# Causal mask of the second score pass: from a TensorE product to a GpSimd select

## The chip, the cores and the metric

The kernel runs on one core of one Trainium2 chip. Its time is the device time of one execution in microseconds (us): the median of three runs is 2180.38 us, the lowest 2177.42, the highest 2181.18. The engines are named as in the profile: PE is TensorE's matmul and PEld its weight load, DVE is VectorE, ACT is ScalarE, POOL is GpSimd, SP is SyncE, which here only issues DMAs.

## The reference

The program is a residual stack of four layers over x of shape 4 x 512 x 256. Each layer adds an attention over a context and then a feed-forward part. The change touches the feed-forward part of the third layer, and of it only the causal attention at its head. For each of 4 batches, 16 heads of 16 columns:

```
wei = einsum("bhtf,bhsf->bhts", q, k) * d ** (-0.5)
wei = where(tril(ones((t, t))), wei, -inf)
attn = einsum("bhts,bhsf->bhtf", softmax(wei, axis=-1), v)
```

A query sees its own key and earlier ones. Then y = x + layernorm(attn), a router picks 2 of 8 experts per token, and the experts follow in later stages.

## The kernel before, in words

`causal_phase` (L1939) is one stage of the program. It returns the results of the layer before to x (steps `return` and `restore`), adds the local attention of the third layer (steps whose names begin with l), normalises, makes q, k and v, does the causal attention, and ends with the layer norm, the router and the expert tables (steps whose names begin with p). It does so for 4 batches in one stream: while batch j is in attention, batch j + 1 is prepared and batch j - 1 is finished.

The order is written out by hand. `Order.put` gives every step a slot, a number; `close` sorts all steps by slot, and every engine walks the same sorted list and does its own share of each step, in that order. Batch j begins at slot 64 j. One slot holds one `max` step and, 24 slots behind it, one `score` step. An engine that waits for a semaphore in one step holds up all its later steps.

The attention goes over the keys twice. Step `max`, for one head and one tile of 128 queries: PE multiplies queries by all keys up to the tile (L2191) and adds the mask `later` by a product with the identity (L2193), into one of 2 banks; DVE takes the row maximum (L2431). Four heads form a group; when its 16 maxima are there they are split in two, turned by PE, copied by ACT and carried by a DMA into two extra rows of the queries (`turn`, L2338).

Step `score`, for one head and one tile of 128 keys: PE multiplies the keys by the queries from that tile on, less the maxima (L2214), and adds the mask `before` on the diagonal 128 x 128 tile by a second product with the identity (L2216); this goes into one of 3 banks. ACT takes the exponential into one of 8 slots of `probs` (L2346). Step `value`, for four heads at once: PE multiplies the four `probs` tiles by the values (L2227). Before, it waits for the exponentials of its four scores.

The slots of these steps are what the prediction counts with. For batch j, score s lies at slot 64 j + 24.1 + s and value v at 64 j + 31.2 + 4 v; value v needs the scores up to number 4 v + 3, so the last that it needs lies 4.1 slots ahead of it.

POOL's steps in this stage, with the slots for batch j counted from 64 j: the three splits of k and q into bf16 parts (`ksplit` at -26.7 and -20.7, `qsplit` at -23.7 and -17.7; four instructions each, L2509 to L2515, each half of the batch); three inverse roots (`lroot` at -79.9, `root` at -46.9, `proot` at 95.2; 18 small instructions each, each waiting for the one before, L2519 to L2529); the gathers of the layer before (`return`, eight indirect DMAs per batch, from slot -114 on in steps of 4 for batches 2 and 3, L751); `pshift` at 80 (L2572), `pgain` at 103.6 and 105.1 (L2551, L2552); and `pscatter` at 130, eight indirect DMAs into the expert table (L2578). DVE's `restore` steps add the gathered rows to x (L759).

`before` is made at the start of the stage by a memset and an affine select on POOL (L2501, L2502).

Of the kernel before, what the change touches and what calls it, by code (L numbers as in the profile page):

```python
# [10 lines left out]
F32 = mybir.dt.float32  # L11
BF16 = mybir.dt.bfloat16
I32 = mybir.dt.int32
U32 = mybir.dt.uint32
ALU = mybir.AluOpType
# [3 lines left out]
P = 128  # L19
B, S, D = 4, 512, 256  # L20
NT = S // P
DC = D // P
H, DK = 16, 16
HG = 4
# [8 lines left out]
LOWEST = -3.0e38  # L33
# [1387 lines left out]
class Order:  # L1421
# [23 lines left out]
    def upto(self, kind, job=0, n=0):  # L1445

        return self.number[(kind, job, n)] + 1
# [491 lines left out]
def causal_phase(nc, m, loc, w, weights, tokens, table, results):  # L1939
# [11 lines left out]
    HALF = H // DC  # L1951
    RH = 3
    SLOTS = 8
    AT_MAX = DK * len(PAIRS)
    DEEP = AT_MAX + 2
# [3 lines left out]
    order = Order()  # L1959
    for j in range(B):  # L1960
# [55 lines left out]
        for c in range(DC):  # L2016
# [11 lines left out]
    STEPS, upto = order.steps, order.upto  # L2028

    sems = ("step gstep masked fixed lstated lrooted lapplied lturned lnt_out lscored lread lshifted lexped lweighed lturned2 "  # L2030
            "lal_out louted ltanhed ladded stated rooted applied turned_n nt_out kmul kout ksplit krest krow0 krow1 qmul "
            "qout qsplit qrest qrow0 qrow1 vmul vout scored1 maxed maxdone turned turn_out mrow scored2 exped valued o_out "
            "selected divided pstated prooted papplied pshifted pnormed pcopied pturned pnt_out plogged plread pdiff pexped ppicked pranked prread "
            "ptargeted scattered restored vset got0 got1 got2 got3")
    bufs = (("qs", [P, RH, HALF, S], BF16), ("ks", [P, RH, HALF, S], BF16), ("v", [P, 2, NT, H, HP], F32),
            ("qf", [P, S], F32), ("kf", [P, S], F32), ("qp", [P, 3, S], BF16), ("kp", [P, 3, S], BF16),
            ("probs", [P, SLOTS, S], F32), ("ot", [P, 2, S], F32), ("mx", [P, 2, NT, HG], F32),
            ("mp", [P, NT, 2, HG], BF16), ("mt", [2 * HG, 2, S], BF16), ("recip", [P, NT, HG], F32),
            ("later", [P, P], BF16), ("before", [P, P], BF16), ("got", [P, 2, 2, D], F32),
            ("sc", [P, NT, NW], F32), ("ltop", [P, NT], F32),  # L2040
            ("sums", [P, NT], F32), ("ex", [P, NT, NW], F32), ("al", [P, NT, NW + 1], F32), ("alt", [NW + 1, S], F32),
            ("shift", [P, NT], F32), ("lshift", [P, NT], F32), ("lrs", [P, NT], F32), ("pshift", [P, NT], F32),
# [11 lines left out]
    with Stage(nc, "causal", sems, bufs, True) as (block, k):  # L2054
# [12 lines left out]
        def half(j, c):  # L2067
            return (2 * j + c) % RH
# [39 lines left out]
        def _(pe):  # L2108
# [7 lines left out]
            for kind, j, n in STEPS:  # L2116
# [60 lines left out]
                elif kind == "max":  # L2177
                    g, t, i = n // (HG * NT), n // HG % NT, n % HG
                    h = g * HG + i
                    c = h // HALF  # L2180
                    if n % (UNITS // DC) == 0:
                        if j == 0 and c == 0:
                            pe.wait_ge(k["fixed"], 16)
                            pe.wait_ge(k["masked"], 2)
                        pe.wait_ge(krow[c], ROWS_EACH * (j + 1))
                        pe.wait_ge(qrow[c], ROWS_EACH * (j + 1))
                    u = order.number[(kind, j, n)]
                    if u >= 2:
                        pe.wait_ge(k["maxed"], u - 1)
                    wide = first_width(n)  # L2190
                    nc.tensor.matmul(m.ps[:, u % 2, 0:wide], k["qs"][0:AT_MAX, half(j, c), h % HALF, t * P:(t + 1) * P],  # L2191
                                     k["ks"][0:AT_MAX, half(j, c), h % HALF, 0:wide], start=True, stop=False)
                    nc.tensor.matmul(m.ps[:, u % 2, t * P:wide], m.ident_b[:], k["later"][:], start=False, stop=True)\  # L2193
                        .then_inc(k["scored1"], 1)
                elif kind == "turn":
                    pe.wait_ge(k["maxdone"], upto("split_max", j, n))
                    bank = take_bank(kind, j, n)
                    for t in range(NT):
                        ins = nc.tensor.matmul(bank[0:2 * HG, t * P:(t + 1) * P],
                                               k["mp"][:, t].rearrange("p a j -> p (a j)"), m.ident_b[:],  # L2200
                                               start=True, stop=True)
                    ins.then_inc(k["turned"], 1)
                elif kind == "score":
                    g, t, i = n // (HG * NT), n // HG % NT, n % HG
                    h = g * HG + i
                    c = h // HALF
                    if n % (HG * NT) == 0:
                        pe.wait_ge(k["mrow"], 16 * upto("turn", j, g))
                    u = order.number[(kind, j, n)]
                    if u >= SCORES:  # L2210
                        pe.wait_ge(k["exped"], u - SCORES + 1)
                    q0 = t * P
                    bank = m.ps[:, BANK_P + u % SCORES, :]
                    nc.tensor.matmul(bank[:, q0:S], k["ks"][0:DEEP, half(j, c), h % HALF, q0:q0 + P],  # L2214
                                     k["qs"][0:DEEP, half(j, c), h % HALF, q0:S], start=True, stop=False)
                    nc.tensor.matmul(bank[:, q0:q0 + P], m.ident_b[:], k["before"][:], start=False, stop=True)\  # L2216
                        .then_inc(k["scored2"], 1)
                elif kind == "value":
                    g, t = n // NT, n % NT
                    if n == 0:  # L2220
                        pe.wait_ge(k["vout"], upto("v", j, DC - 1))
                    pe.wait_ge(k["exped"], upto("score", j, HG * n + HG - 1))
                    u = order.number[(kind, j, n)]
                    if t == 0 and u:
                        pe.wait_ge(k["o_out"], u // NT)
                    for i in range(HG):
                        ins = nc.tensor.matmul(m.ps[HP * i:HP * (i + 1), BANK_O, t * P:S],  # L2227
                                               k["v"][:, j % 2, t, g * HG + i, :], k["probs"][:, (HG * u + i) % SLOTS, t * P:S],
                                               start=(t == 0), stop=(t == NT - 1))
                    ins.then_inc(k["valued"], 1)  # L2230
                elif kind == "select":
                    pe.wait_ge(k["o_out"], upto(kind, j, n))
                    bank = take_bank(kind, j, n)
                    for t in range(NT):
                        ins = nc.tensor.transpose(bank[:, t * P:(t + 1) * P], k["ot"][:, n % 2, t * P:(t + 1) * P],
                                                  m.ident[:])
                    ins.then_inc(k["selected"], 1)
                elif kind == "pturn":
                    pe.wait_ge(k["pnormed"], 2 * (j + 1))
                    bank = take_bank(kind, j, n)  # L2240
                    for t in range(NT):
                        ins = nc.tensor.transpose(bank[:, t * P:(t + 1) * P], m.ys[:, j, t, n * P:(n + 1) * P], m.ident[:])
                    ins.then_inc(k["pturned"], 1)
                elif kind == "plogit":
                    pe.wait_ge(k["pnt_out"], upto("pturn", j, DC - 1))
                    bank = take_bank(kind, j, n)
                    for t in range(NT):
                        for c in range(DC):
                            ins = nc.tensor.matmul(bank[:, t * E2:(t + 1) * E2], turned_rows[:, c, t * P:(t + 1) * P],
                                                   weights.gate2[:, c, :], start=(c == 0), stop=(c == DC - 1))  # L2250
                    ins.then_inc(k["plogged"], 1)
                elif kind == "prank":
                    pe.wait_ge(k["ppicked"], j + 1)
                    bank = take_bank(kind, j, n)
                    blocks = NT + 1
                    nc.tensor.matmul(bank[:, 0:blocks * E2], m.earlier[:], k["taken"][:].rearrange("p t e -> p (t e)"),
                                     start=True, stop=False)
                    for back in range(1, blocks):
                        ins = nc.tensor.matmul(bank[:, back * E2:blocks * E2], m.ones[:],
                                               k["taken"][:, 0:blocks - back].rearrange("p t e -> p (t e)"),  # L2260
                                               start=False, stop=(back == blocks - 1))
                    ins.then_inc(k["pranked"], 1)
# [235 lines left out]
        def _(pool):  # L2498
            g = nc.gpsimd
            link = linker(pool, k["gstep"])  # L2500
            link(g.memset(k["before"][:], 0.0))  # L2501
            g.affine_select(out=k["before"][:], in_=k["before"][:], compare_op=ALU.is_ge, fill=LOWEST, base=0,  # L2502
                            pattern=[[1, P]], channel_multiplier=-1).then_inc(k["masked"], 1)
            link(g.memset(k["v"][:], 0.0))
            g.memset(k["v"][:, :, :, :, DK:DK + 1], 1.0).then_inc(k["vset"], 1)

# [24 lines left out]
            for kind, j, n in STEPS:  # L2531
# [31 lines left out]
                elif kind == "qsplit":  # L2563
                    pool.wait_ge(k["qout"], upto("qout", j, n))
                    if j + n:
                        pool.wait_ge(qrow[1 - n], ROWS_EACH * (j + n))
                    split(j, n, k["qf"], k["qp"], k["qsplit"], k["qrest"], kind)
                elif kind == "pshift":
                    pool.wait_ge(k["turned_n"], upto("turn_n", j, DC - 1))
                    for h in range(2):  # L2570
# [241 lines left out]
```

## Time and profile before

| what | before |
|---|---|
| median of the runs | 2180.38 us |
| the profiled execution | 2191.36 us |
| its span | 2189.7 us |
| granted TensorE clock over the span | 0.862 |
| PE busy / PEld busy | 1618.2 / 993.5 us |
| DVE / ACT / POOL busy | 904.5 / 740.8 / 709.3 us |

The profiled execution is 11 us longer than the median of the runs, and 1.7 us longer than its own span. Shares of busy time over the whole span mix many stages; the stage of the change runs from about 957 us to 1340 us of the span, and its score steps from 984 us to 1299 us. A row of a timeline gives the start in us, the duration in us, the engine, the line, the operation, what it writes and reads, and in brackets how long its engine had been idle and what ended that. The granted clock is 1.00 where TensorE runs at 2.4 GHz and 0.50 where it runs at 1.2 GHz.

### The profile page before, as it was taken

Reading aid. Unit: us, or ns where it says so; the run is one execution under the profiler, and the core shown is the slowest. Engines: PE = TensorE matmul, PEld = TensorE weight load, DVE = VectorE, ACT = ScalarE, POOL = GpSimd, SP = SyncE. Lnnn points to the kernel's source line nnn. Section 1 sums busy time; section 2 is a strip of 40 time slices with the busy share of each in tenths; the row PEclk is TensorE's granted clock in tenths of the full one; section 3 lists DMA queues with packets and bytes.
Section 4 is the critical chain, followed back from the end, with each engine's and each line's share of the span. In section 5 each row is a group of like instructions: output and inputs, shape, how many; then the busy total and the mean of one; then the engine's idle time right before and its main releaser. Section 6 shows DMA issues by size and latency. Waiting matters only on the chain. (4 is left out here: it accounts for less than half of the span.)

```text
span 2189.7 us, 25883 instructions
## 1 busy us (share of the span) xinstructions
PE 1618.2 (74%) x8296; PEld 993.5 (45%) x8296; DVE 904.5 (41%) x2416; ACT 740.8 (34%) x1314; POOL 709.3 (32%) x1238
## 2 busy tenths in 40 slices
PE   5898989899996686457777861999999422336993
PEld 3333323333334374233444431888888312324772
DVE  3466666666564643224554641011101455530011
ACT  2365665566563042114445550222222000001110
POOL 3533454443202453335154443222120122204202
PEclk8899999999997798568998995999999655557997
DMA  5633132323205244053251300656655000105432
GB/s 163 91 50 53 31 45 45 50 40 46 45 1 159 13 131 110 24 59 56 33 76 16 55 11 29 213 182 200 195 177 172 25 29 29 30 10 159 137 121 84
DMA packets 155045, 174.78 MB, mean 80 GB/s; under 512 B 30632, under 2 KB 138717, under 8 KB 154913
## 3 DMA queue, kind: packets, MB, share of 16 engines
q1 hardware_dynamic: 138113, 145.13, 28.1%
q0 software_dynamic: 14208, 25.53, 4.9%
q10 hardware_dynamic: 2592, 2.49, 0.4%
q8 instruction: 68, 1.11, 0.2%
q14 instruction: 64, 0.52, 0.1%
HBM read 111.00 MB, written 23.36 MB: 61 GB/s over the span
## 5 line engine op out<-in xcount | busy, mean ns | idle before, releaser
L1830 DVE TENSOR_REDUCE ctxat_mx<-banks 128x1 f32<-128x512 f32 x512 | 333.8, 686 | 190.8 <-PE banks L1608 190.1
L1778 ACT ACTIVATE ctxat_probs<-banks 128x1024 f32<-128x1024 f32 x256 | 261.0, 1024 | 172.4 <-PE banks L1629 167.5
L1079 ACT ACTIVATE mx_hidden<-banks,mx_b 128x256 f32<-128x256 f32 (+1 forms) x248 | 121.0, 488 | 447.9 <-PE banks L1054 447.9
L1066 PE MATMUL banks<-mx_w,mx_hidden 128*128 128x256 f32 (+1 forms) x1120 | 251.2, 382 | 4.0 <-ACT mx_hidden L1079 1.2
L1054 PE MATMUL banks<-mx_xt,mx_w 128*128 128x256 f32 (+1 forms) x992 | 239.3, 400 | 9.2 <-DMA mx_b<-in_m_b 9.2
L1066 PEld LDWEIGHTS banks<-mx_w,mx_hidden 128*128 128x128 f32 (+1 forms) x1120 | 202.8, 184 | 46.1 <-ACT mx_hidden L1079 10.1
L1054 PEld LDWEIGHTS banks<-mx_xt,mx_w 128*128 128x128 f32 x992 | 191.3, 194 | 52.4 <-issue 14.5
L1608 PE MATMUL banks<-ctxat_ks,ctxat_qs 99*128 99x512 bf16 x512 | 189.2, 388 | 30.2 <-DVE ctxat_mx L1830 25.7
L2431 DVE TENSOR_REDUCE causal_mx<-banks 128x1 f32<-128x128 f32 (+3 forms) x256 | 119.5, 488 | 150.7 <-PE banks L2193 148.0
L987 POOL DMA_INDIRECT mx_xg<-tokens,mx_ids x70 | 68.7, 982 | 273.1 <-PE banks L1040 226.1
L1629 PE MATMUL banks<-ctxat_qs,ctxat_ks 101*128 101x512 bf16 x512 | 153.7, 382 | 0.6 <-ACT ctxat_probs L1778 0.5
L2346 ACT ACTIVATE causal_probs<-banks 128x512 f32<-128x512 f32 (+3 forms) x256 | 105.0, 437 | 123.2 <-PE banks L2216 111.1
L1608 PEld LDWEIGHTS banks<-ctxat_ks,ctxat_qs 99*128 99x128 bf16 x512 | 49.3, 96 | 203.5 <-DVE ctxat_mx L1830 146.9
L1643 PE MATMUL banks<-ctxat_probs,ctxat_v 128*32 128x512 f32 x1024 | 137.3, 608 | 0.4 <-ACT ctxat_probs L1778 0.4
L1088 DVE COPY mx_xt<-banks 128x512 f32<-128x512 f32 (+1 forms) x31 | 22.5, 726 | 266.7 <-PE banks L1040 266.7
L1099 DVE TENSOR_TENSOR mx_res<-banks,mx_b 128x256 f32<-128x256 f32 (+1 forms) x70 | 29.7, 424 | 232.0 <-PE banks L1066 232.0
L125 PE MATMUL banks<-ident,n 128*128 128x128 f32 x64 | 15.7, 428 | 144.9 <-DVE n L116 144.9
L2191 PE MATMUL banks<-causal_ks,causal_qs 96*128 96x128 bf16 (+3 forms) x256 | 83.9, 330 | 45.6 <-DVE causal_mx L2431 43.9
L2214 PE MATMUL banks<-causal_qs,causal_ks 98*128 98x512 bf16 (+3 forms) x256 | 81.4, 322 | 14.9 <-DMA causal_qs<-causal_mt 10.3
L125 PEld LDWEIGHTS banks<-ident,n 128*128 128x128 f32 x64 | 12.3, 218 | 147.5 <-DVE n L116 147.2
L1907 POOL TENSOR_SCALAR ctxat_mp<-ctxat_mx 128x16 bf16<-128x16 f32 x32 | 8.2, 257 | 218.9 <-DVE ctxat_mx L1830 218.8
L1629 PEld LDWEIGHTS banks<-ctxat_qs,ctxat_ks 101*128 101x128 bf16 x512 | 49.8, 99 | 57.4 <-issue 21.5
(517 smaller groups left out, 2670.8 us busy)
## 6 DMA issues: line engine op xcount, KB each, us to landing
mx_w<-in_m_w SPq DMA_DIRECT2D x62, 1024.0 KB, 5.2
ctxat_ks<-ctxat_kp SPq DMA_DIRECT2D x96, 128.0 KB
ctxat_qs<-ctxat_qp SPq DMA_DIRECT2D x96, 128.0 KB, 4.5
results<-mx_res SPq DMA_DIRECT2D x62, 128.0 KB, 1.7
causal_ks<-causal_kp SPq DMA_DIRECT2D x48, 128.0 KB, 4.5
causal_qs<-causal_qp SPq DMA_DIRECT2D x48, 128.0 KB, 5.4
results<-expert_res SPq DMA_DIRECT2D x46, 128.0 KB, 2.1
mx_b<-in_m_b SPq DMA_DIRECT2D x31, 128.0 KB, 7.1
```

The lines of the kernel that those rows point to most:

```text
L1054: ins = nc.tensor.matmul(m.ps[:, 2 + n % 4, 0:rows], k["w1"][:, i % 2, c, f * P:(f + 1) * P], k["xt"][:, i % 2, c, :], start=(c == 0), sto ...
L1066: ins = nc.tensor.matmul(m.ps[0:tiles[t], 6 + u % 2, 0:D], k["hidden"][:, i % 2, f, starts[t]:starts[t] + tiles[t]], k["w2"][:, i % 2, f, ...
L1079: nc.scalar.activation(k["hidden"][:, i % 2, f, :], m.ps[:, 2 + n % 4, 0:rows], ACT.Relu, bias=k["b1"][:, i % 2, f:f + 1]).then_inc(k["rel ...
L1608: nc.tensor.matmul(m.ps[:, u % 2, :], k["qs"][0:ROW_MAX, half(j, c), h % HALF, t * P:(t + 1) * P], k["ks"][0:ROW_MAX, half(j, c), h % HALF ...
L1629: ins = nc.tensor.matmul(m.ps[:, BANK_P + 2 * (u % 2) + a, :], k["ks"][0:ROWS, half(j, c), h % HALF, t * P:(t + 1) * P], k["qs"][0:ROWS, h ...
L1643: ins = nc.tensor.matmul(m.ps[HP * i:HP * (i + 1), BANK_O, :], k["v"][:, j % 2, t, g * HG + i, :], k["probs"][:, (2 * u + i // 2) % 4, i % ...
L1778: nc.scalar.activation(k["probs"][:, u % 4, :, :], m.ps[:, at:at + 2, :], ACT.Exp)\
L1830: v.tensor_reduce(k["mx"][:, g % 2, n // HG % NT, n % HG:n % HG + 1], m.ps[:, u % 2, :], AX_X, ALU.max)\
L2191: nc.tensor.matmul(m.ps[:, u % 2, 0:wide], k["qs"][0:AT_MAX, half(j, c), h % HALF, t * P:(t + 1) * P], k["ks"][0:AT_MAX, half(j, c), h % H ...
L2214: nc.tensor.matmul(bank[:, q0:S], k["ks"][0:DEEP, half(j, c), h % HALF, q0:q0 + P], k["qs"][0:DEEP, half(j, c), h % HALF, q0:S], start=Tru ...
L2346: nc.scalar.activation(k["probs"][:, u % SLOTS, q0:S], m.ps[:, BANK_P + u % SCORES, q0:S], ACT.Exp)\
L2431: v.tensor_reduce(k["mx"][:, g % 2, n // HG % NT, n % HG:n % HG + 1], m.ps[:, u % 2, 0:first_width(n)], AX_X, ALU.max).then_inc(k["maxed"], 1)
```

## The change

The score step's second product (L2216) goes; the first one now ends the accumulation and signals. The memset and the affine select that made `before` go with it. In its place POOL gets a share in every `score` step: it waits until ACT has written the exponential, and overwrites, in the diagonal 128 x 128 tile of `probs`, the entries of later keys with 0. It signals a new semaphore, `chosen`, and the value step waits for `chosen` instead of `exped`. ACT's wait for a free slot of `probs` and PE's wait for a free bank are unchanged. The select is placed in POOL's list at the slot of its score.

```diff
@@ tensor, max
-                            pe.wait_ge(k["masked"], 2)
+                            pe.wait_ge(k["masked"], 1)
@@ tensor, score
-                                     k["qs"][0:DEEP, half(j, c), h % HALF, q0:S], start=True, stop=False)
-                    nc.tensor.matmul(bank[:, q0:q0 + P], m.ident_b[:], k["before"][:], start=False, stop=True)\
+                                     k["qs"][0:DEEP, half(j, c), h % HALF, q0:S], start=True, stop=True)\
                         .then_inc(k["scored2"], 1)
@@ tensor, value
-                    pe.wait_ge(k["exped"], upto("score", j, HG * n + HG - 1))
+                    pe.wait_ge(k["chosen"], upto("score", j, HG * n + HG - 1))
@@ gpsimd, before the steps
-            link(g.memset(k["before"][:], 0.0))
-            g.affine_select(out=k["before"][:], in_=k["before"][:], compare_op=ALU.is_ge, fill=LOWEST, base=0,
-                            pattern=[[1, P]], channel_multiplier=-1).then_inc(k["masked"], 1)
@@ gpsimd, steps
+                elif kind == "score":
+                    u = order.number[(kind, j, n)]
+                    pool.wait_ge(k["exped"], u + 1)
+                    q0 = n // HG % NT * P
+                    probs = k["probs"][:, u % SLOTS, q0:q0 + P]
+                    g.affine_select(out=probs, in_=probs, compare_op=ALU.is_ge, fill=0.0, base=0, pattern=[[1, P]],
+                                    channel_multiplier=-1).then_inc(k["chosen"], 1)
```

## Rows read from the trace of the kernel before

**Rows 1.** Groups by line, 985-1299 us: count, busy us, mean ns, idle.
```profile
L2216 PE MATMUL banks<-causal_before,ident_b 128*128 128x128 bf16 x256 | 58.2, 229 | 0.0
...
L2431 DVE TENSOR_REDUCE causal_mx<-banks 128x1 f32<-128x384 f32 (+3 forms) x232 | 109.5, 493 | 98.1 <-PE banks L2193 95.5
```

**Rows 2.** Waits, 985 to 1299 us: us in total, times, longest us.
```profile
ACT causal_probs L2346 <- PE banks L2216: 111.1, 90, 11.3
...
PE banks L2191 <- DVE causal_mx L2431: 37.7, 20, 8.7
...
DVE xs L759 <- DMA causal_got<-results,pair_rows: 27.7, 5, 7.8
...
PE banks L2214 <- DMA causal_qs<-causal_mt: 10.3, 2, 9.3
```

**Rows 3.** Windows: length, busy of PE, PEld, DVE, ACT, POOL, then PEclk.
```profile
985.00:1299.00 314.00, 248.54 (x1917) 137.76 (x1915) 165.93 (x462) 153.72 (x363) 132.12 (x240) 0.90 0.28 43
...
1196.00:1217.00 21.00, 20.79 (x150) 11.75 (x148) 9.89 (x22) 13.14 (x32) 19.00 (x20) 1.00 0.58 76
```

**Rows 4.** Timeline of PE, a mask product and what follows: start, duration us.
```profile
1230.16 0.22 PE L2216 MATMUL banks<-causal_before,ident_b 128*128 128x128 bf16 x1
1230.22 0.27 PE L2191 MATMUL banks<-causal_ks,causal_qs 96*128 96x256 bf16 x1
```

**Rows 5.** Groups of POOL by line: the 128x128 affine selects of the kernel.
```profile
L1397 POOL TENSOR_SCALAR_AFFINE_SELECT ident<-ident 128x128 f32<-128x128 f32 x1 | 0.3, 287 | 0.0
...
L1405 POOL TENSOR_SCALAR_AFFINE_SELECT later<-later 128x128 f32<-128x128 f32 x1 | 0.5, 534 | 0.0
...
L2502 POOL TENSOR_SCALAR_AFFINE_SELECT causal_before<-causal_before 128x128 bf16<-128x128 bf16 x1 | 0.3, 295 | 0.2 <-POOL causal_before L2501 0.2
```

**Rows 6.** Timeline of DVE at 13 us, beside L1405.
```profile
13.85 0.68 DVE L1371 TENSOR_TENSOR const_dparts<-const_drest,const_dparts 4x512 bf16<-4x512 f32 x1
```

**Rows 7.** Timeline of POOL, the steps that later scores would queue behind.
```profile
1111.89 1.01 POOL L751 DMA_INDIRECT causal_got<-results,pair_rows  x1 [0.15 <-issue]
...
1146.70 1.08 POOL L2578 DMA_INDIRECT table<-token_ids,causal_targets  x1 [18.78 <-DVE causal_targets L2495]
...
1179.62 0.19 POOL L2519 COPY causal_var<-causal_mv 128x4 f32<-128x4 f32 x1 [20.34 <-DVE causal_mv L2383]
...
1196.25 0.61 POOL L2509 CAST causal_kp<-causal_kf 128x512 bf16<-128x512 f32 x1 [0.65 <-ACT causal_kf L2312]
...
1215.14 1.17 POOL L2515 TENSOR_TENSOR causal_qp<-causal_qf,causal_qp 128x512 bf16<-128x512 f32 x1
...
1229.58 1.08 POOL L2578 DMA_INDIRECT table<-token_ids,causal_targets  x1 [13.26 <-DVE causal_targets L2495]
...
1238.57 0.96 POOL L2578 DMA_INDIRECT table<-token_ids,causal_targets  x1 [0.30 <-issue]
...
1257.59 0.19 POOL L2519 COPY causal_var<-causal_pmv 128x4 f32<-128x4 f32 x1 [15.55 <-DVE causal_pmv L2383]
...
1262.52 0.23 POOL L2529 TENSOR_SCALAR causal_pshift<-causal_pshift 128x4 f32<-128x4 f32 x1
...
1288.39 1.08 POOL L2578 DMA_INDIRECT table<-token_ids,causal_targets  x1 [19.25 <-DVE causal_targets L2495]
```

**Rows 8.** Timeline of PE: first product of five value steps.
```profile
1181.37 0.42 PE L2227 MATMUL banks<-causal_probs,causal_v 128*32 128x256 f32 x4
...
1213.61 0.85 PE L2227 MATMUL banks<-causal_probs,causal_v 128*32 128x384 f32 x8
...
1231.50 0.42 PE L2227 MATMUL banks<-causal_probs,causal_v 128*32 128x256 f32 x4
...
1261.52 0.64 PE L2227 MATMUL banks<-causal_probs,causal_v 128*32 128x256 f32 x8
...
1289.72 0.42 PE L2227 MATMUL banks<-causal_probs,causal_v 128*32 128x256 f32 x4
```

**Rows 9.** Windows, one of five stretches just after PE stood over 5 us.
```profile
1024.50:1030.50 6.00, 6.00 (x21) 3.11 (x22) 3.54 (x13) 0.49 (x1) 1.39 (x4) 0.50 0.01 4
```

More of the change, by code:

```diff
@@ L2031, in causal_phase @@
             "lal_out louted ltanhed ladded stated rooted applied turned_n nt_out kmul kout ksplit krest krow0 krow1 qmul "
-            "qout qsplit qrest qrow0 qrow1 vmul vout scored1 maxed maxdone turned turn_out mrow scored2 exped valued o_out "
+            "qout qsplit qrest qrow0 qrow1 vmul vout scored1 maxed maxdone turned turn_out mrow scored2 exped chosen valued o_out "
             "selected divided pstated prooted papplied pshifted pnormed pcopied pturned pnt_out plogged plread pdiff pexped ppicked pranked prread "
@@ L2038, in causal_phase @@
             ("mp", [P, NT, 2, HG], BF16), ("mt", [2 * HG, 2, S], BF16), ("recip", [P, NT, HG], F32),
-            ("later", [P, P], BF16), ("before", [P, P], BF16), ("got", [P, 2, 2, D], F32),
+            ("later", [P, P], BF16), ("got", [P, 2, 2, D], F32),
             ("sc", [P, NT, NW], F32), ("ltop", [P, NT], F32),
```

## The prediction

> **What bounds the kernel now.** I read the page first for the clock and the busy shares, then only the stretch in which score steps run. The waits of that stretch say who is late: ACT stands 111.1 us for the very product that is to go, PE stands 37.7 us for DVE, and DVE 27.7 us for gathers of the layer before, in five long waits [rows 2]. The windows say how full the engines are: of 314 us PE is busy 248.5, at a mean clock of 0.90, DVE 165.9 and POOL 132.1 [rows 3]. So PE sets the pace of the stage, with short halts, and POOL has room on average. But POOL's room is not spread evenly: the timeline of POOL shows holds of 5 to 20 us in which it does one thing after another [rows 7], and in the stretch from 1196 to 1217 us it is busy 19.0 of 21 us while PE is busy 20.8 at full clock [rows 3]. Today nothing in the attention waits for POOL there; POOL works for later batches. After the change each value step waits for POOL.
>
> **What goes.** 256 products of 128 columns [rows 1]. Their mean duration of 229 ns is not their price, because products overlap: the next product starts 0.06 us after a mask product at full clock [rows 4], and at half clock twice that. So 256 x 0.06 = 15 us at the least and 31 us at the most; at the stage's clock of 0.90 (a fifth of the time at half) 256 x (0.8 x 0.06 + 0.2 x 0.12) = 18 us. It shows only where PE is last, 79% of the stretch by its busy share: 14 us. About 3 us of that fall in the five slots in front of some nine halts on POOL (9 x 5 x 0.07), where PE only comes earlier to a wait. I take 11 us. The weight loads of these products lie under the product ahead of them, and I count none. The memset and select at the stage's start go too: 0.3 us for the select [rows 5], once.
>
> **What comes.** 256 selects on POOL, 128 x 128 in f32. The trace has three of that size: 287 ns, 295 ns and 534 ns [rows 5]. I take 0.29, because two of three agree. Between two small instructions that wait for each other POOL loses some 0.08 us: a root's 18 instructions take 5.16 us from the first to the end of the last (1257.59 to 1262.75), and the two shown last 0.19 and 0.23, say 0.2 each [rows 7]: 5.16 / 18 - 0.2. So 0.37 us a select, 0.61 at worst. In all 95 us, which with 132 leaves POOL idle a quarter of the stretch. Where POOL keeps up, the selects cost nothing: a value step has 4.1 slots of lead on its last score, at 314 / 256 = 1.2 us a slot about 5 us, against 0.4 us. The cover is gone where POOL stands in a hold longer than this lead. PE then stands at the value step, and with it the maxima, DVE and ACT, because PE takes its steps in order.
>
> **The holds, one by one.** For each: when POOL is through, plus the selects between it and the value step at 0.37 us, against the time at which PE took that value step before [rows 8].
> - `pscatter` of batch 1 (slot 194): eight indirect DMAs from 1229.58 to 1239.53 [rows 7]. Two selects (194.1, 195.1) follow, then value 10 of batch 2 (199.2): 1240.27 against 1231.50. Late by 8.8 us.
> - `pscatter` of batch 2 (slot 258) starts at 1288.39 and takes the same 9.95 us [rows 7]: 1298.34 + 0.74 = 1299.08, against 1289.72 for value 10 of batch 3. Late by 9.4 us.
> - `root` of batch 3 (145.1): it starts when DVE has the moments, at 1179.62 [rows 7], and takes 5.16 us; with two selects 1185.52, against 1181.37 for value 14 of batch 1 (151.2). Late by 4.1 us.
> - The splits and gains from slot 165.3 to 174.3: six steps from 1196.25 to 1216.31 [rows 7]. Ten selects now lie among them (3.7 us), and six ahead of them (2.2 us), of which 0.65 us fits in POOL's idle time. POOL is through at 1221.6; value 5 of batch 2 (179.2) stood at 1213.61. Late by 8.0 us.
> - `proot` of batch 2 (223.2): through at 1262.75 [rows 7], four selects more, 1264.2, against 1261.52 for value 2 of batch 3. Late by 2.7 us.
> - Smaller ones of the same kind, `lroot` of batch 3, `pgain` of batch 2 and `pshift` of batch 3: each at most like the last, so 0 to 8 us; I take 3.
> - Gathers: PE already stands for POOL where DVE waits for a gathered tile [rows 2]. The gather at 1111.89 [rows 7] gets ten selects ahead of it since the `proot` before (3.7 us); the last gather of batch 2 gets four (1.5 us). Together 5.2 us, from nothing (if DVE comes later anyway) to 8.5 us at the dear price.
>
> This makes 41 us. Two further holds I count as covered. `pscatter` of batch 0 starts at 1146.70 [rows 7], but PE stands in the same place up to 9.3 us for the rows of maxima that a DMA brings [rows 2]. `root` of batch 2 lies where PE stands for DVE, which waits for a gather. If the DMA of the maxima comes quickly next time, some 6 us are to be added.
>
> **The clock.** After a long halt PE runs at half clock: in the stretch after one, 0.50 for 6.0 us, with PE busy throughout [rows 9]. Four of the new halts are that long or nearly. Five us at half clock lose at most 2.5 us each, 10 in all, nothing if PE isn't last there; I take 6. Against it, DVE and ACT catch up during a halt and the next slots find no waits: eight halts at 0 to 1 us, I take 3.
>
> **The sum.** +41 for the holds, +6 for the clock, -3 for catching up, -11 for the products: +33 us. The profiled execution of 2191.36 us becomes 2224. The median of the runs is 11 us shorter than that execution; the same 33 us on 2180.4 give 2213.
>
> **The rivals.**
> - The holds are covered. If PE finds other waits at the same places, as at 1146.70, the change keeps its gain. For it: two holds are covered already. Against it: the large holds fall where PE is almost full (20.8 of 21 us) and stands for nothing. Were all covered but the second `pscatter`, after which no maxima are left to do, the sum is 9 - 18 = -9 us or better, down to -18: 2162 to 2171, about 2167. It decides from the point where the late holds add up to less than the 11 to 18 us of the products, that is if three quarters of my 41 us are not seen.
> - The balance comes out near nothing: the products are worth 31 us and a third of the holds is covered: 41 x 0.67 + 3 - 31 = 0, so 2180.
> - The selects are slow. The one of 534 ns [rows 5] ran beside a DVE operation on two SBUF operands that began at 13.85 [rows 6]; the one for `ident`, of the same size, took 287. At 0.61 us a select, the 0.24 us more count 2 + 2 + 2 + 16 + 4 times in the holds (6.2 us), 14 times in the gathers (3.4) and in the smaller ones (about 3): +13, so 2226. Against it: of DVE's 165.9 us in the stretch 109.5 are maxima read from PSUM [rows 1]. The Trainium skill (SBUF — State Buffer, "Who interferes with whom") says that a VectorE instruction with two SBUF inputs and a GpSimd instruction that reads SBUF shut each other out, and that `tensor_reduce` never does. By that rule the rival is met only beside the few two-operand steps, and my 0.29 holds nearly everywhere; rows 5 and 6 agree with its first half, and no row here shows the second.
>
> **The numbers.** My own case, slower by 15 to 60 us, gets 0.78; slow selects 0.10; near nothing 0.05; covered holds 0.07. About 0.2%, 4.4 us, is what a measurement of this kernel can tell from no change. Slower by more than that 0.88, within it 0.05, faster 0.07. The range: at the low end the products at 31 us instead of an effective 11 (-20) and no clock loss (-6) leave 7, so 2188; I set 2190. At the high end the dear select (+13), the uncovered scatter (+6), the full clock loss (+4) and the smaller holds at their most (+5) make 61, of which not all come together; I set 2240.
>
> **What would show it.** In the profile after, the group of L2216 is gone, and POOL has a group of 256 selects of about 0.29 us. Value steps (L2227) wait for POOL, in about ten long waits and not in many short ones: near 9 us each behind `pscatter` of batches 1 and 2, near 8 in sum in the splits of batch 3, 3 to 5 behind roots. ACT's waits for PE change their releaser but keep or grow their sum. The granted clock of the stage falls below 0.90. I am wrong if PE's waits for POOL add up to less than 20 us, if they are short and spread over all slots (then the lead is too small and the price per slot is another), if selects take over 0.4 us, or if the time lies under 2185.

## The result and the profile after

The median after is 2220.23 us (2215.17 to 2220.61) against 2180.57 us before in the same rounds: a ratio of 1.0179, with an interval of 1.0162 to 1.0197. The change makes the kernel about 40 us slower. The prediction said 2213 us in a range of 2190 to 2240.

The page of the kernel after, its span and the busy times of the engines (share of the span, instructions):

```profile
span 2213.1 us, 25624 instructions
...
PE 1621.3 (73%) x8040; PEld 984.0 (44%) x8040; DVE 906.5 (41%) x2416; ACT 739.2 (33%) x1314; POOL 775.7 (35%) x1492
```

PE has 256 products fewer and is busy 3 us longer than before (1618.2). POOL has 66 us more. The profiled execution after took 2215.17 us, that of before 2191.36, which lay 11 us above its median. That of after lies 5 us below its own median. So the profiles stand only 24 us apart, the medians 40. From the start of the first exponential of the score steps to the start of the last one 313.3 us pass before (985.2 to 1298.5) and 347.8 us after (981.1 to 1328.9): 34.5 us more, in the stage of the change. The first value step comes 4.3 us earlier after than before, and past the last one some 7 us of the lag shrink again; I read the 11 us as lying in those other stretches, but did not locate them.

Groups of the page of after, the select and the value step (busy us, mean ns of one, then idle time ahead):

```profile
L2569 POOL TENSOR_SCALAR_AFFINE_SELECT causal_probs<-causal_probs 128x128 f32<-128x128 f32 x256 | 70.8, 295 | 112.0 <-ACT causal_probs L2345 109.6
...
L2226 PE MATMUL banks<-causal_probs,causal_v 128*32 128x128 f32 (+3 forms) x512 | 55.9, 514 | 44.9 <-POOL causal_probs L2569 44.8
```

The select costs 295 ns, as the small rows of before said [rows 5]. PE's value step (L2227 before, L2226 now) stands 44.8 us for POOL, for which it never stood before. The waits of after over the score steps, from 985 to 1330 us, answer to [rows 2]:

```profile
ACT causal_probs L2345 <- PE banks L2214: 137.2, 97, 11.4
...
PE banks L2226 <- POOL causal_probs L2569: 44.8, 12, 9.5
PE banks L2191 <- DVE causal_mx L2430: 31.3, 24, 8.6
DVE xs L759 <- DMA causal_got<-results,pair_rows: 29.2, 6, 7.6
```

ACT has a new releaser and waits longer (111.1 before). Twelve waits for POOL come in; PE's wait for DVE falls by 6.4 us and its wait for the DMA of the maxima from 10.3 to 3.5 us, because the new halts stand in the same places. That leaves 44.8 - 6.4 - 6.8 = 31.6 us. The timeline of PE after shows the seven long ones:

```profile
1072.31 1.08 PE L2226 MATMUL banks<-causal_probs,causal_v 128*32 128x256 f32 x8 [5.41 <-POOL causal_probs L2569]
...
1156.54 1.08 PE L2226 MATMUL banks<-causal_probs,causal_v 128*32 128x256 f32 x8 [5.97 <-POOL causal_probs L2569]
...
1184.14 1.08 PE L2226 MATMUL banks<-causal_probs,causal_v 128*32 128x256 f32 x8 [4.14 <-POOL causal_probs L2569]
...
1215.27 1.93 PE L2226 MATMUL banks<-causal_probs,causal_v 128*32 128x512 f32 x8 [4.28 <-POOL causal_probs L2569]
...
1251.21 1.08 PE L2226 MATMUL banks<-causal_probs,causal_v 128*32 128x256 f32 x8 [8.76 <-POOL causal_probs L2569]
...
1279.81 1.08 PE L2226 MATMUL banks<-causal_probs,causal_v 128*32 128x256 f32 x8 [2.34 <-POOL causal_probs L2569]
...
1317.69 1.08 PE L2226 MATMUL banks<-causal_probs,causal_v 128*32 128x256 f32 x8 [9.46 <-POOL causal_probs L2569]
```

These are the value steps that the prediction named, two of them as covered, and in the splits the halt comes one value step earlier: 1215.27 is value 4 of batch 2, not value 5. What POOL does meanwhile, its timeline says, here for the halt that ends at 1251.21 (the `pscatter` step is L2581 now, L2578 before [rows 7]):

```profile
1240.66 1.09 POOL L2581 DMA_INDIRECT table<-token_ids,causal_targets  x1 [0.82 <-DVE causal_targets L2494]
...
1249.64 0.96 POOL L2581 DMA_INDIRECT table<-token_ids,causal_targets  x1 [0.31 <-issue]
1250.62 1.50 POOL L2569 TENSOR_SCALAR_AFFINE_SELECT causal_probs<-causal_probs 128x128 f32<-128x128 f32 x6
```

Eight indirect DMAs hold POOL from 1240.66 to 1250.6; then six selects that had piled up run in 1.50 us, 0.25 us each. PE goes on after the second. The windows of after give PE's busy time and the clock, first for all score steps, then for the 6 us at the end of the last long halt and behind it (columns as in [rows 3]):

```profile
981.00:1329.00 348.00, 253.40 (x1649) 128.42 (x1651) 165.37 (x462) 152.76 (x363) 202.76 (x494) 0.82 0.25 39
...
1317.00:1323.00 6.00, 4.98 (x26) 1.88 (x27) 0.00 (x0) 2.94 (x6) 3.04 (x12) 0.50 0.00 0
```

The same place before, where PE had not stood (its first product of this value step is at 1289.72 [rows 8]):

```profile
1289.00:1295.00 6.00, 4.97 (x46) 2.36 (x50) 0.68 (x2) 4.75 (x14) 4.48 (x6) 1.00 0.02 2
```

For the same 5 us of busy time PE does 46 instructions at full clock and 26 at half clock; 11 of the 46 are mask products, which after no longer has. The value step itself takes 1.08 us in the row at 1317.69, and before

```profile
1289.72 0.64 PE L2227 MATMUL banks<-causal_probs,causal_v 128*32 128x256 f32 x8
```

Set against [rows 3], the longer stretch has two parts. PE's idle time grew from 65.5 us (314 less 248.5) to 94.6 (348 less 253.4), by 29.1 us. PE's busy time grew by 4.9 us although 256 products are gone. The mean clock went from 0.90 to 0.82, which is 314 x 0.10 x 2 = 63 us at half clock before and 348 x 0.18 x 2 = 125 us after.

### The profile page after: what moved, and what is told of

The parts are those of the page before. It is cut to its first block and busy times, and to the rows that moved or that the text cites. A ratio compares the mean times of both kernels' runs of the same rounds, so it can differ in the third digit from the quotient of the medians.

```text
span 2213.1 us, 25624 instructions
## 1 busy us (share of the span) xinstructions
PE 1621.3 (73%) x8040; PEld 984.0 (44%) x8040; DVE 906.5 (41%) x2416; ACT 739.2 (33%) x1314; POOL 775.7 (35%) x1492
## 3 DMA queue, kind: packets, MB, share of 16 engines
q8 instruction: 66, 1.08, 0.2%
## 5 line engine op out<-in xcount | busy, mean ns | idle before, releaser
L2191 PE MATMUL banks<-causal_ks,causal_qs 96*128 96x128 bf16 (+3 forms) x256 | 89.7, 355 | 38.4 <-DVE causal_mx L2430 37.1
L2569 POOL TENSOR_SCALAR_AFFINE_SELECT causal_probs<-causal_probs 128x128 f32<-128x128 f32 x256 | 70.8, 295 | 112.0 <-ACT causal_probs L2345 109.6
L2214 PE MATMUL banks<-causal_qs,causal_ks 98*128 98x512 bf16 (+3 forms) x256 | 87.0, 351 | 7.7 <-ACT causal_probs L2345 4.0
L2226 PE MATMUL banks<-causal_probs,causal_v 128*32 128x128 f32 (+3 forms) x512 | 55.9, 514 | 44.9 <-POOL causal_probs L2569 44.8
```

## Experiments

My theory: the halts behind POOL's long steps make the loss, and the products that went were worth about 11 us. The main rivals: a price on every slot; POOL's time as such, whoever waits for it; products worth nothing, or far more. The ratios are to the kernel before, run on the same chip in the same rounds; a ratio is also given in us of a 2180 us kernel. The kernel after stands at 1.0179, or +39.

### What the products are worth

**Neither product nor select.** The kernel after without its selects, with value steps that wait for the exponentials. The second pass is left unmasked, so the results are not those of the reference; the scale keeps the exponentials finite.

```diff
-                elif kind == "score":
-                    g.affine_select(out=probs, in_=probs, ...).then_inc(k["chosen"], 1)
-                    pe.wait_ge(k["chosen"], upto("score", j, HG * n + HG - 1))
+                    pe.wait_ge(k["exped"], upto("score", j, HG * n + HG - 1))
-                    m.ps[:, BANK_P + u % SCORES, q0:S], ACT.Exp)
+                    m.ps[:, BANK_P + u % SCORES, q0:S], ACT.Exp, scale=0.001)
```

> Neither the second product nor the select: the second pass is left unmasked, and the exponential gets a scale of 0.001 so that nothing overflows; value steps wait for the exponentials as before. Holds theory (the 256 products are worth little, POOL's long steps cost the rest): 11 us under the kernel before, 2170, between 2162 and 2175. Rival, a price per slot (products are worth nothing, each select costs a fixed delay): 2180 as before.

Measured: 0.9987 [0.9974, 1.0000], -3 us (0 to -6). The windows of this kernel over its score steps:

```profile
985.00:1293.00 308.00, 239.21 (x1661) 123.57 (x1658) 162.50 (x462) 152.53 (x363) 131.00 (x239) 0.88 0.29 44
```

PE's busy time is 9.3 us shorter than before, where 256 x 0.06 = 15 us is the least that the products take at full clock. The clock is 0.88 where it was 0.90: 74 us at half clock instead of 63, and PE's idle time grows by 3.3 us. So 6 us are left in the profiles and 3 in the medians. The 11 us of the prediction are out. Where the rest went is read from one execution each, and this one has one of the two lowest clocks over the span among the ten of this kernel (0.856; they go up to 0.862, which the profile of before has too): that fewer products lower the clock is not shown.

**Product and select.** The kernel before, with the selects and the wait for them added.

```diff
@@ the kernel before, with its product
-                    pe.wait_ge(k["exped"], upto("score", j, HG * n + HG - 1))
+                    pe.wait_ge(k["chosen"], upto("score", j, HG * n + HG - 1))
+                elif kind == "score":
+                    g.affine_select(out=probs, in_=probs, ...).then_inc(k["chosen"], 1)
```

> The kernel before, its mask product kept, with the selects and the wait for them added on top. Holds theory: the changed kernel's 2220 plus the 11 us that the products are worth, 2231, between 2225 and 2238. Price per slot with worthless products: 2220.

Measured: 1.0166 [1.0145, 1.0186], +36 us; not above the change itself, where I had expected 11 us more. Its windows over the score steps and its waits:

```profile
982.00:1331.00 349.00, 260.56 (x1906) 142.14 (x1904) 164.63 (x462) 154.45 (x363) 204.05 (x495) 0.85 0.25 39
```

```profile
PE banks L2227 <- POOL causal_probs L2573: 40.7, 9, 9.1
```

With the same products as before PE is busy 12.0 us longer, at a clock of 0.85 instead of 0.90: I take that as what the lower clock costs, twice the 6 us predicted. With the products gone as well (the kernel after) PE is busy 7.2 us less, and the time is no shorter: PE stands 6.2 us longer (94.6 against 88.4), and the clock is 0.82 instead of 0.85. So the selects and the wait for them make the loss by themselves, and beside them the products are worth nothing that these runs can tell.

### Whether the holds make it

**Scatter in eight steps, two slots apart.** The kernel after; POOL issues one of the eight DMAs in each step.

```diff
-        order.put(at + 130, "pscatter", j)
+        for i in range(2 * NT):
+            order.put(at + 130 + 2.0 * i, "pscatter", j, i)
...
```

> The changed kernel, but pscatter's eight DMAs are eight steps two slots apart (130, 132, ... 144) in place of one step. Holds theory: the two waits behind pscatter of batches 1 and 2 (8.8 and 9.6 us in the changed kernel) go, and some clock with them: 2203, between 2198 and 2208. Price per slot: the same number of selects and waits, so 2220 within 3.

Measured: 1.0085 [1.0063, 1.0107], 20 us less than the change. Its waits, 985 to 1330 us:

```profile
PE banks L2227 <- POOL causal_probs L2570: 25.3, 13, 5.4
```

The two halts of 8.76 and 9.46 us are gone, and the waits for POOL fall from 44.8 to 25.3 us. Not one select fewer runs. A price on every slot would have left the time as it was.

**Eight slots more of lead.** The kernel after with value steps 8 slots later, 16 slots of `probs` in place of 8, and the steps that follow the values 3 to 8 slots later.

```diff
-    order.put(at + LAG + 7 + 4 * v + 0.2, "value", j, v)
+    order.put(at + LAG + 15 + 4 * v + 0.2, "value", j, v)
...
```

> The changed kernel with value steps 8 slots later, so 12.1 slots of lead in place of 4.1; probs gets 16 slots, each only as wide as its key tile needs, three small tiles move into weights that are done with, and the steps behind the last value step move by 3 to 14 slots. Holds theory: the holds of up to 10 us are covered, some 31 us and their clock loss come back and the gathers' 5 us remain: 2184, between 2174 and 2195. Contention or clock as the cause: the selects and their neighbours are the same, so over 2205.

Measured: 1.0092 [1.0067, 1.0117], 19 us less than the change, and less of a gain than I expected. Its waits, then two rows of its timeline of PE:

```profile
PE banks L2200 <- DVE causal_mx L2439: 43.0, 35, 11.8
...
PE banks L2250 <- POOL ys L2557: 6.9, 1, 6.9
PE banks L2235 <- POOL causal_probs L2578: 4.3, 1, 4.3
```

```profile
1115.43 0.61 PE L2200 MATMUL banks<-causal_ks,causal_qs 96*128 96x512 bf16 x1 [11.83 <-DVE causal_mx L2439]
...
1213.56 1.12 PE L2250 MATMUL banks<-ident,ys 128*128 128x128 f32 x4 [6.92 <-POOL ys L2557]
```

One wait of a value step for POOL is left, 4.3 us. But PE stands elsewhere: 11.83 us for DVE, which waits for a gather, and 6.92 us for `pgain` on POOL, a step that I had moved. With more lead at the value step, the next thing that POOL does late holds PE.

**Roots and splits cut too.** On top of the spread scatter, roots in 6 parts 0.9 slots apart, splits in 4 parts 0.75 slots apart.

```diff
-        order.put(at - 46.9, "root", j)
+        [order.put(at - 46.9 + 0.9 * i, "root", j, i) for i in range(6)]
...
+                for i in range(3):
+                    order.put(at + slot + 2.05 + 0.75 * i, kind + "more", j, 3 * c + i)
```

> The changed kernel with POOL's long steps cut up and spread over the slots: pscatter in eight parts 2 slots apart, each root in six parts 0.9 slots apart, each split of k or q in its four instructions 0.75 slots apart. Holds theory: PE's 44.8 us of waits for selects fall under 15 us and the time to 2190, between 2182 and 2198, because the gathers stay late and POOL stays full in the splits. Price per slot: 2210 or more, as the number of selects and semaphores is the same.

Measured: 1.0041 [1.0027, 1.0055], +9 us. Of the change's 39 us, cutting holds has removed 30, with every select in place. Its waits, 991 to 1306 us:

```profile
PE banks L2194 <- DVE causal_mx L2433: 30.8, 23, 9.7
PE banks L2229 <- POOL causal_probs L2586: 16.6, 14, 4.1
```

The longest wait is now PE's for DVE, 9.7 us, where DVE waits for a gather; no wait for POOL is over 4.1 us. What cutting the roots and splits does in a kernel without selects was not run.

### Gathers, and how full POOL is

**The kernel before with earlier gathers.** The products stay, no select; the eight `return` steps of batches 2 and 3 in pairs from slot -114 to -96.5, not up to -86.

```diff
-                order.put(at - 114 + 4 * n, "return", j, n)
+                order.put(at + (-114, -113.5, -107, -106.5, -104, -103.5, -97, -96.5)[n], "return", j, n)
```

> The kernel before, its mask product kept and no selects, with the gathers of batches 2 and 3 placed ahead of the POOL steps that they queued behind (slots -114, -113.5, -107, -106.5, -104, -103.5, -97, -96.5 of their batch in place of every fourth slot from -114). If PE's long halts of the kernel before come from gathers that start late on POOL, DVE's 27.7 us of waits for them go, and with them some half clock: 2158, between 2150 and 2172. If the DMA itself is slow, 2180 as before.

Measured: 0.9860 [0.9835, 0.9884], 31 us faster than before. Its windows over the score steps, and its waits of DVE:

```profile
989.00:1277.00 288.00, 245.28 (x1909) 136.69 (x1907) 164.39 (x461) 153.38 (x363) 131.34 (x240) 0.92 0.30 46
```

```profile
DVE xs L759 <- DMA causal_got<-results,pair_rows: 1.2, 2, 1.0
```

DVE's wait for gathers falls from 27.7 us to 1.2, and PE's idle time from 65.5 us to 42.7. This version beats both kernels, and it is the kernel before with only the places of the gathers in the order changed.

**The same with the scatter spread.** I thought that the scatter might also cause PE's 9.3 us wait for the DMA of the maxima.

```diff
@@ the kernel before, gathers early
-        order.put(at + 130, "pscatter", j)
+        for i in range(2 * NT):
+            order.put(at + 130 + 2.0 * i, "pscatter", j, i)
```

> The kernel before, with its mask product and without selects, with the gathers placed early and pscatter in eight parts 2 slots apart. The 10 us that PE stands for the DMA of the maxima beside pscatter of batch 0 went in every run with a spread pscatter. If pscatter in one piece holds that DMA up, this kernel is 10 us under early gathers alone: 37 us under the kernel before, between 30 and 45. If that wait only moved, it is the 26 us of the early gathers again.

Measured: 0.9878 [0.9861, 0.9895], no different. The wait is still there (9.4 us), so the scatter isn't its cause. What is, stays open: the trace gives no landing for that DMA.

**The change with all holds cut and early gathers.**

```diff
@@ the kernel after, scatter spread, roots and splits cut
-                order.put(at - 114 + 4 * n, "return", j, n)
+                order.put(at + (-114, -113.5, -107, -106.5, -104, -103.5, -97, -96.5)[n], "return", j, n)
```

> The changed kernel with POOL's long steps cut up and the gathers placed early. Holds theory: the gain of the early gathers adds to that of the cut: 2168, between 2158 and 2180, at most 10 us over the kernel before with early gathers alone. Price per slot: over 20 us above that one.

Measured: 1.0003 [0.9988, 1.0017]. That is level with the kernel before and 31 us behind early gathers alone. I had expected at most 10 us behind, and over 20 was what the price on every slot would give: this one came out on the rival's side. Its windows over the score steps and its waits of PE:

```profile
991.00:1297.00 306.00, 249.36 (x1642) 127.83 (x1641) 164.68 (x460) 153.27 (x363) 198.91 (x487) 0.86 0.28 44
```

```profile
PE banks L2229 <- POOL causal_probs L2586: 29.5, 17, 4.5
PE banks L2194 <- DVE causal_mx L2433: 11.3, 20, 2.7
```

PE waits less for DVE (30.8 to 11.3 us) and more for POOL (16.6 to 29.5). These are 17 short waits, so most of the 64 value steps still wait for nothing, and a price on every slot is not what the trace shows. But without long holds the selects still cost: POOL is busy 199 of 306 us, and a select behind an ordinary step of POOL can be late too.

**Selects that nobody waits for.** The kernel before with one 128 x 128 select per score step on a tile of its own.

```diff
+                elif kind == "score":
+                    ...
+                    g.affine_select(out=k["spare"][:], in_=m.later[:], ...).then_inc(k["chosen"], 1)
```

> The kernel before, its mask product kept; POOL does a 128 x 128 select in each score step, from a constant tile into a tile of its own, and nobody waits for it. Holds theory: without the wait only the gathers and splits behind the selects come later, 5 us: 2185, between 2182 and 2190. Contention of the selects with DVE's operands, or POOL's time as such, as the cause: over 2195.

Measured: 1.0062 [1.0038, 1.0086], +14 us, more than I expected. Its windows over the score steps:

```profile
984.00:1305.00 321.00, 251.60 (x1915) 139.55 (x1912) 164.30 (x462) 153.69 (x363) 199.14 (x474) 0.88 0.28 42
```

The stretch is 7 us longer than in the profile of before. PE's idle time there is 69.4 us (65.5 before) and its busy time 251.6 (248.5). DVE's wait for gathers is 29.9 us (27.7 before), PE's for the DMA of the maxima 14.6 (10.3 before). Of the other 7 us of the ratio 5 lie behind the score steps, where PE waits for the last `pgain`, 14.4 us before and now

```profile
PE banks L2242 <- POOL ys L2552: 19.4, 1, 19.4
```

POOL runs 22 selects there that had queued behind the last `pscatter` of the score steps, and only then the root that `pgain` needs. So the time that selects take on POOL costs something even where no value step waits, by what stands behind them. The last 5 us are this kernel's own: in the kernel after the same wait is 14.35 us.

### The price of a select

**Each select twice.**

```diff
-                    g.affine_select(out=probs, in_=probs, ...).then_inc(k["chosen"], 1)
+                    for _ in range(2):
+                        ins = g.affine_select(out=probs, in_=probs, ...)
+                        if _ == 0:
+                            link(ins)
+                    ins.then_inc(k["chosen"], 1)
```

> The changed kernel with each select done twice, the second after the first. Holds theory: only selects inside holds and ahead of gathers are seen: 26 + 14 of them at 0.37 us, 15 us, 3 in the smaller holds and a few for the clock: 20 us over the changed kernel, between 12 and 30, so 60 us over the kernel before. Price per slot: all 256 at 0.37, some 95 us over the changed kernel.

Measured: 1.0301 [1.0276, 1.0326], 27 us over the change. The waits of PE:

```profile
PE banks L2226 <- POOL causal_probs L2570: 66.9, 17, 10.2
```

The selects take 75 us more on POOL and PE's waits for it grow by 22 us. A price on each slot would have added the 75 us and more.

**One select for four heads.**

```diff
-                    pe.wait_ge(k["chosen"], upto("score", j, HG * n + HG - 1))
+                    pe.wait_ge(k["chosen"], order.number[(kind, j, n)] + 1)
...
+                    if u % HG < HG - 1:
+                        continue
...
-                    probs = k["probs"][:, u % SLOTS, q0:q0 + P]
+                    at = u % SLOTS - HG + 1
+                    probs = k["probs"][:, at:at + HG, q0:q0 + P]
...
```

> The changed kernel with one select for the four heads of a value step (128 x 512) in place of four of 128 x 128. By the rows of 128 and 256 columns a select of 512 takes about 0.96 us, so POOL gets 67 us in place of 95. Holds theory: the holds stay, the gathers come 2 us earlier: 36 us over the kernel before, between 28 and 42. If POOL's time as such is what costs, 12 us less than the changed kernel or more: 28 or under.

Measured: 1.0122 [1.0103, 1.0140], +27 us, 12 less than the change and below what I expected (28 to 42). By my own bounds it speaks for the rival that POOL's time as such is what costs (28 or under). The group of its select:

```profile
L2572 POOL TENSOR_SCALAR_AFFINE_SELECT causal_probs<-causal_probs 128x512 f32<-128x512 f32 x64 | 40.6, 638 | 121.8 <-ACT causal_probs L2345 121.7
```

Four tiles cost 638 ns and not 4 x 295, so POOL has 30 us less to do. PE's waits for POOL are hardly shorter, 39.1 us instead of 44.8.

**The same with all holds cut and early gathers.**

```diff
@@ the kernel after, holds cut, gathers early
+                    if u % HG < HG - 1:
+                        continue
```

> The changed kernel with one select for four heads, POOL's long steps cut up and the gathers early: the best of the change. Holds theory: within 5 us of holds_cut_early, which stood level with the kernel before, or up to 8 us under it; not as fast as the kernel before with early gathers (26 us under).

Measured: 1.0002 [0.9992, 1.0011]. Even the best form of the change that I found is level with the kernel before and 27 to 31 us behind early gathers without it.

## Why the prediction held, and where it did not

The sign held, and so did the mechanism and the places for the long holds: spreading `pscatter` gave back 20 us, cutting roots and splits as well 30. It is not the whole cost. Selects cost something without a value step that waits (14 us in the kernel where nobody waits, 5 of them in a place where the change loses nothing), and with all holds cut and the gathers early they leave the kernel 31 us behind the kernel before with early gathers; how much of this is POOL's time as such stays open. The sum came out by luck in part, because two missed terms on PE's busy time are offset by one on its idle time: 33 us predicted, 34.5 measured over the score steps (40 in the medians). The last two rows of the table below were measured in other kernels and don't add up with the rest.

| step | predicted, us | measured, us | from |
|---|---|---|---|
| `pscatter` of batch 1 | 8.8 | 8.76 | halt at 1251.21 |
| `pscatter` of batch 2 | 9.4 | 9.46 | halt at 1317.69 |
| `root` of batch 3 | 4.1 | 4.14 | halt at 1184.14 |
| splits and gains of batch 3 | 8.0 | 4.28 + 0.90 | halts at 1215.27, 1223.66 |
| `proot` of batch 2 | 2.7 | 2.34 | halt at 1279.81 |
| two covered holds | 0 | 11.4, less 13.2 | 5.41 and 5.97 in, waits for DVE and DMA out |
| smaller ones | 3 | 3.6 | four waits of 0.3 to 1.4 |
| gathers | 5.2 | about 0 | DVE's wait 27.7 to 29.2, PE's wait for DVE falls |
| products | -11 | -3 (0 to -6) | the kernel with neither |
| clock | +6 | about +12 | PE's busy time, with product and select |

- The select's price: right, 0.295 us, on a thinner ground than it seemed. The trace of before has a fourth select of that size, right behind L1405, beside three steps of DVE with two SBUF operands; 0.29 was two of four and not two of three:

```profile
L1407 POOL TENSOR_SCALAR_AFFINE_SELECT earlier<-earlier 128x128 bf16<-128x128 bf16 x1 | 1.1, 1094 | 0.0
```

- The loss between two selects: sized too high. What stands between two of them is not what I took from a root: selects don't wait for each other, and queued ones run in 0.25 us each, not 0.37. With 0.12 us less for each of 16 selects the splits' 8.0 us come down to 6.1, and the value steps there did slip 6.3 us (4.2, then 2.2), of which 5.2 are halts; whether a lower clock is the rest is not shown.
- The covered holds: right. `pscatter` of batch 0 and `root` of batch 2 halt PE 11.4 us, but PE's waits for the DMA and for DVE shrink by 13.2. The halt of 5.41 us at 1072.31, before value 14 of batch 0, stands in for this one of before, which lies between values 14 and 15 and is gone:

```profile
1081.12 0.50 PE L2191 MATMUL banks<-causal_ks,causal_qs 96*128 96x384 bf16 x1 [6.43 <-DVE causal_mx L2431]
```

- Gathers: the step failed in this kernel. Their bound from below ("if DVE comes later anyway") came out: DVE's wait for them grew by 1.5 us only and PE's wait for DVE fell. With selects that nobody waits for, DVE's wait grew by 2.2 us.
- Products: the step that failed most. I priced PE's work by its full clock and its busy share. Measured alone the products give back 9.3 us of busy time in the profile, and 3 us remain in the medians; in the profile the half-clock time grows from 63 to 74 us and PE's idle time by 3.3. Beside the selects the runs tell nothing of them from 0.
- Clock: mis-sized. I counted four halts at most 2.5 us each. The half-clock time doubled to 125 us, and PE's busy time with the same products is 12.0 us longer.
- Idle time: 41 - 3 = 38 us predicted, 29.1 measured (gathers, shorter queued selects). Busy time: -11 + 6 = -5 predicted, +4.9 measured. The two misses of 9 and 10 us cancel. The prediction of the sum was better than its terms.
- Rivals: the rival of covered holds falls, because 31.6 us of new waits are left after those that shrank are taken off. The balance near nothing falls too: the products were worth 3 us, not 31. Slow selects fall by the durations: the median of the 256 is 292 ns and only three took over 350 ns, the longest 558. The Trainium skill (SBUF — State Buffer, "Who interferes with whom") says that a VectorE instruction with two SBUF inputs contends with a GpSimd instruction that reads SBUF, and that `tensor_reduce` on this chip never does. The trace of after agrees with both: 102 of the selects ran beside a maximum on DVE and no two-operand step, none of them over 305 ns, and the three over 350 ns (387, 557 and 558) each ran beside a DVE step with two SBUF operands.

The other signs came out as written, but for the splits (5.2 us, not near 8): L2216 is gone, 256 selects of 0.29 us, seven long waits and five short ones (about ten were expected), ACT's sum up, the clock under 0.90. What is open: where the 5 us lie by which the medians' 40 exceed the stage's 34.5, the same 5 us by which the profiled execution of after lies below its median, and the cause of PE's wait for the DMA of the maxima.

## What to carry to other kernels

An engine with time left on average can be a bad place for work that others wait for: look at its longest run of steps in order, and set it against the lead that the waiting engine has. Take a halt from the timeline, place by place; it came out within 0.4 us here in four of five places. Don't price work taken from TensorE at its full clock where other engines feed it: 15 us by that price were worth 3 here. And before an engine's step is lightened, see who is late ahead of it: moving the eight gathers of each of two batches in the order was worth 27 to 31 us in two runs, taking 256 products away 3.

## What the runs showed of the hardware

- A select of 128 x 128 f32 takes 295 ns on GpSimd and one of 128 x 512 takes 638: 343 ns for 384 more columns, 0.9 ns each. Single selects in the trace of before took 287 ns for 128 x 64 (L913) and 512 ns for 128 x 256 (L564), so the time does not grow evenly with the columns.
- The granted clock of the stage, one execution each: 0.90 before, 0.85 with the selects and the product kept, 0.82 with the selects and no product. The 0.88 of the kernel with neither comes from an execution with one of the two lowest clocks of its ten.
- Eight indirect DMAs in a row hold GpSimd for 10 us, 0.95 to 1.09 us each and some 0.30 us between them, before and after alike.
